# Reordering the node and edge pipelines of a two-layer graph kernel: transposes, copies and filler products

### What does this kernel compute?

```python
def _layer(h, src, dst, norm, n_nodes, W, b, g, be):
    h = h @ W
    h = jax.ops.segment_sum(h[src] * norm[:, None], dst, num_segments=n_nodes) + b
    h = jnp.tanh(h)
    mu = jnp.mean(h, axis=-1, keepdims=True)
    var = jnp.mean(jnp.square(h - mu), axis=-1, keepdims=True)
    return (h - mu) * jax.lax.rsqrt(var + LN_EPS) * g + be
...
h = jnp.maximum(_layernorm(x, axis=-1), 0.0)
x = x + _L0_gnn_ref(h, ...)     # two such layers, every node has a loop to itself
h = jnp.maximum(_layernorm(x, axis=-1), 0.0)
x = x + _L1_gnn_ref(h, ...)     # edges only: h + mean of sigmoid(..) * softplus(..)
```

### What was edited?

On ScalarE, the three node copies run in the order tp3, tp2, tp1 and ahead of `node_h` (`node_out`), not behind it; the copy and the tanh of the second edge pass move from the end of a step to the start of the next; the search's `count_even` moves to the end of the step. On TensorE, tp3 is turned first and tp1 after its copy, q3 goes before q1, the product of the second edge pass goes behind the filler of the next step, and the filler is 4 products (was 2) in steps of the second edge pass and 1 (was 2) in steps with nodes alone.

```diff
 def node_copies(t):
+    if (t - 4).within(NU):
+        copy_ut(0, DA, node.s_tp3, node.s_ut3, t - 4, 4)
+    if (t - 2).within(NU):
+        copy_ut(1, DA, node.s_tp2, node.s_ut2, t - 2)
     if t.within(NU):
         copy_ut(0, DA, node.s_tp1, node.s_ut1, t)
-    if (t - 2).within(NU):
-        copy_ut(1, DA, node.s_tp2, node.s_ut2, t - 2)
-    if (t - 4).within(NU):
-        copy_ut(0, DA, node.s_tp3, node.s_ut3, t - 4, 4)
...
-def tanh2(t):
+def first_copies2(t):
     if t.within(EU + 1):
         copy_ut(2, DZ, e2.s_tp1, e2.s_ut1, t)
+def tanh2(t):
+    if t.within(EU + 1):
         tanh(e2.a2[:, t.slot], 2, fct2[:, t.slot, :, 1], e2.s_q1, e2.s_a2, t, 1 if t.number == EU else G)
...
 def step(s):          # ScalarE
     a, b = s - S1, s - S2
     relu_x(node, s, NU)
+    first_copies2(b - 1)
     node_second(s - 1)
+    tanh2(b - 1)
     relu_x(edge, a, EU)
-    count_even(s - 1)
+    node_copies(s)
     node_out(s)
-    node_copies(s)
     edge_out(a)
     out2(b)
     edge_copies(a)
...
     edge_tanhs(a)
-    tanh2(b)
+    count_even(s - 1)
...
 def node_turns(t):    # TensorE
-    c, a1 = node, t - 2
+    c, a1, a2 = node, t - 2, t - 4
+    if a2.within(NU):
+        pe.wait_ge(c.s_a2_std.sem, c.s_a2_std.upto(a2))
+        if (t - 1).within(NU):
+            pe.wait_ge(c.s_ut1.sem, c.s_ut1.upto(t - 1))
...
+        turn(c.a2[:, a2.slot], 0, DA, c.s_tp3)
     if a1.within(NU):
         pe.wait_ge(c.s_a1_std.sem, c.s_a1_std.upto(a1))
         turn(c.a1[:, a1.slot, :, 0:DA], 1, DA, c.s_tp2)
+
+def node_products(t):
+    c, a2 = node, t - 4
+    if a2.within(NU):
+        pe.wait_ge(c.s_ut3.sem, c.s_ut3.upto(a2))
     if t.within(NU):
...
         turn(c.u[:, t.c % 2], 0, DA, c.s_tp1)
...
+    if a2.within(NU):
+        if (a2 - 1).exists:
+            pe.wait_ge(c.s_x1.sem, c.s_x1.upto(a2 - 1))
+        product(1, w1z, c.s_q3, of=4)
     if t.within(NU):
         pe.wait_ge(c.s_ut1.sem, c.s_ut1.upto(t))
...
         product(0, w0, c.s_q1)
...
 def step(s):          # TensorE
...
     elif (s - S2).within(EU):
-        busy(s, 2)
+        busy(s, 4)
     elif s.within(NU):
-        busy(s, 2)
+        busy(s, 1)
+    product2(t - 1)
     node_turns(s)
```

More of the change, by code:

```diff
@@ L1008, in copies2 @@
                     copy_ut(3, DA, e2.s_tp3, e2.s_ut3, t - 2)
+            def first_copies2(t):
+                if t.within(EU + 1):
+                    copy_ut(2, DZ, e2.s_tp1, e2.s_ut1, t)
             def tanh2(t):
                 if t.within(EU + 1):
-                    copy_ut(2, DZ, e2.s_tp1, e2.s_ut1, t)
                     tanh(e2.a2[:, t.slot], 2, fct2[:, t.slot, :, 1], e2.s_q1, e2.s_a2, t, 1 if t.number == EU else G)
@@ L1130, in node_turns @@
             def node_turns(t):
-                c, a1 = node, t - 2
[L1132 to L1135, removed]
+                c, a1, a2 = node, t - 2, t - 4
[3 more added lines that the diff above has]
+                        pe.wait_ge(c.s_ut1.sem, c.s_ut1.upto(t - 1))
+                    elif (a2 - 1).exists:
+                        pe.wait_ge(c.s_ut3.sem, c.s_ut3.upto(a2 - 1))
+                    turn(c.a2[:, a2.slot], 0, DA, c.s_tp3)
                 if a1.within(NU):
@@ L1141, in node_products @@
                 c, a2 = node, t - 4
+                if a2.within(NU):
+                    pe.wait_ge(c.s_ut3.sem, c.s_ut3.upto(a2))
+                if t.within(NU):
+                    pe.wait_ge(c.s_relu.sem, c.s_relu.upto(t))
+                    pe.wait_ge(c.s_u.sem, c.s_u.upto(t))
+                    if not a2.within(NU) and (t - 1).exists:
+                        pe.wait_ge(c.s_ut1.sem, c.s_ut1.upto(t - 1))
+                    turn(c.u[:, t.c % 2], 0, DA, c.s_tp1)
+                if a2.within(NU):
+                    if (a2 - 1).exists:
+                        pe.wait_ge(c.s_x1.sem, c.s_x1.upto(a2 - 1))
+                    product(1, w1z, c.s_q3, of=4)
                 if t.within(NU):
                     pe.wait_ge(c.s_ut1.sem, c.s_ut1.upto(t))
[L1144 to L1149, removed]
                     if (t - 3).exists:
@@ L1152, in node_products @@
                     product(0, w0, c.s_q1)
[L1153 to L1157, removed]
             def node_second(t):
@@ L1225, in first2, with product2 @@
                     turn(e2.u[:, t.c % 2], 2, DZ, e2.s_tp1, m)
+            def product2(t):
+                if t.within(EU + 1):
                     pe.wait_ge(e2.s_ut1.sem, e2.s_ut1.upto(t))
@@ L1228, in first2 @@
                         pe.wait_ge(e2.s_a2.sem, e2.s_a2.upto(t - 1))
-                    product(2, w1e, e2.s_q1, m)
+                    product(2, w1e, e2.s_q1, 1 if t.number == EU else G)
             def fetch(s):
@@ L1247, in busy @@
                     pe.wait_ge(node.s_ut1.sem, node.s_ut1.upto(s - 1))
-                if (s - 5).exists:
-                    pe.wait_ge(node.s_ut3.sem, node.s_ut3.upto(s - 5))
                 for _ in range(n if s.number != 0 else 0):
```

### Where does the old version spend its time?

The page is one execution under the profiler, slowest core; times in us unless marked ns, Lnnn a source line. Parts: engine busy times, 40 slices in busy tenths (PEclk is TensorE's granted clock), DMA queues, the critical chain, the costliest instruction groups (busy, mean ns, idle before and its releaser), DMA issues.

```text
span 2695.3 us, 56917 instructions
## 1 busy us (share of the span) xinstructions
PE 2222.6 (82%) x12878; PEld 1775.3 (66%) x12878; DVE 2116.5 (79%) x9938; ACT 2084.8 (77%) x6438; POOL 1195.3 (44%) x1489
## 2 busy tenths in 40 slices
PE   3888878889888888888888888888888888688985
PEld 2777757666666666766666666666666666576764
DVE  6777779998999999878777777776888887466664
ACT  2778859998999999876666666667888888477775
POOL 0000046766776765033333333320666661066665
PEclk9888879999999999888888878889999999699897
DMA  5232224444444444334444444443677774366663
GB/s 169 86 100 89 70 73 129 142 124 131 134 140 125 142 126 139 103 119 128 135 134 131 135 133 136 136 130 101 178 198 193 193 198 133 85 163 163 165 161 92
DMA packets 441327, 361.19 MB, mean 134 GB/s; under 512 B 273621, under 2 KB 428528, under 8 KB 441028
## 3 DMA queue, kind: packets, MB, share of 16 engines
q1 hardware_dynamic: 409591, 327.13, 40.0%
q0 software_dynamic: 31584, 32.51, 6.0%
HBM read 220.67 MB, written 161.66 MB: 142 GB/s over the span
## 4 chain that ended last, share of the span: by engine, by line
ACT 39%; PE 38%; DVE 13%; issue 8%; DMA 1%; SPq 1%; DVEq 0%; POOL 0%; ACTq 0%; POOLq 0%
PE q L1097 21%; ACT node_h L906 9%; PE tp L1092 8%; ACT ut L894 6%; ACT node_a L899 4%; PE tp L1251 4%; ACT node_u L920 3%; ACT e_h L906 2%; ACT ud L928 2%; ACT edge_u L920 2%; PE q L1303 2%; ACT edge_h L906 2%; ACT sums L1029 1%; ACT L1082 1%; DVE sums L1754 1%
## 5 line engine op out<-in xcount | busy, mean ns | idle before, releaser
L894 ACT COPY ut<-tp 97x512 f32<-97x512 f32 (+1 forms) x836 | 464.6, 588 | 202.5 <-PE tp L1092 200.9
L1251 PE MATMUL tp<-ut,ident 97*128 97x512 f32 x1074 | 546.3, 646 | 0.0
L899 ACT ACTIVATE node_a<-q,rstd_all 128x96 f32<-128x96 f32 x1568 | 406.7, 347 | 70.8 <-PE q L1097 70.0
L1092 PE MATMUL tp<-ident,node_a 128*97 128x128 f32 x1568 | 260.2, 291 | 166.5 <-ACT ut L894 164.2
L1733 DVE SCALAR_TENSOR_TENSOR node_x<-q,rstd_all,node_x 128x96 f32<-128x96 f32 x784 | 243.7, 311 | 168.3 <-PE q L1097 168.3
L1097 PE MATMUL q<-w,ut 97*128 97x96 f32 x2354 | 316.9, 278 | 37.3 <-ACT ut L894 36.4
L1092 PEld LDWEIGHTS tp<-ident,node_a 128*97 128x97 f32 x1568 | 199.9, 172 | 203.7 <-ACT ut L894 161.1
L1251 PEld LDWEIGHTS tp<-ut,ident 97*128 97x128 f32 x1074 | 205.5, 205 | 179.8 <-issue 179.8
L906 ACT ACTIVATE node_h<-node_x,node_nb,rstd_all 128x96 f32<-128x96 f32 x784 | 304.3, 478 | 24.8 <-DVE node_nb L1662 24.4
L1097 PEld LDWEIGHTS q<-w,ut 97*128 97x128 f32 x2354 | 290.8, 194 | 49.3 <-ACT ut L894 44.6
L1097 PE MATMUL q<-w1z,ut 97*128 97x96 f32 x1962 | 283.1, 289 | 44.5 <-ACT ut L894 44.5
(11 more groups left out here) (289 smaller groups left out, 4586.7 us busy)
## 6 DMA issues: line engine op xcount, KB each, us to landing
node_x<-in_x_dram SPq DMA_DIRECT2D x392, 192.0 KB, 3.3
out_dram<-node_o SPq DMA_DIRECT2D x196, 192.0 KB
sum_tab<-sums SPq DMA_DIRECT2D x98, 192.0 KB, 1.9
hs<-h_src SPq DMA_DIRECT2D x98, 192.0 KB, 3.2
xd<-src_rows SPq DMA_DIRECT2D x25, 512.0 KB, 3.9
z_src<-edge_a SPq DMA_DIRECT2D x49, 196.0 KB, 2.9
z_dst<-ad SPq DMA_DIRECT2D x49, 196.0 KB, 3.0
zs<-z_src SPq DMA_DIRECT2D x49, 196.0 KB, 2.5
```

The source lines that it names most:

```text
L894: nc.scalar.copy(ut[0:n, k if to is None else to, :], TPS[k][0:n, :]).then_inc(ready.sem, 1)
L899: i = nc.scalar.activation(to[:, g, 0:D], qv(k, g), ACT.Tanh, scale=scale[:, g:g + 1])
L1092: i = pe.transpose(TPS[k][0:n, g * P:(g + 1) * P], rows[:, g, :], ident[:, :])
L1251: pe.matmul(TPS[0][:, :], ident[0:DA, :], ut[0:DA, 0, :], start=True, stop=True)
```

### How fast was the old version?

| | us |
|---|---|
| median of 3 runs (2697.75 to 2706.63) | 2701.15 |
| the profiled execution | 2697.05 |
| its span | 2695.3 |
| busy: PE, DVE, ACT, POOL | 2222.6, 2116.5, 2084.8, 1195.3 |
| search steps: starts of two `node_a` tanhs in a row | 229.85, 240.70 |
| steps of the first edge pass: ACT `node_h` on the chain of waits | 791.83, 806.47, 821.27 |
| steps of the second edge pass: PE turns of `node_u` | 1503.79, 1519.73, 1531.40, 1544.02 |
| node steps with held rows: PE turns of `node_u` | 2142.91, 2150.25, 2157.53 |

### What happened to the run time?

Slower: a run takes 16.8% more time than it did.

The changed kernel takes 3154.86 us (3147.43 to 3156.33), the kernel before 2699.45 us on the same chip: a ratio of 1.1677, 95% interval [1.1646, 1.1707]. That is 455 us slower. The profiled execution has a span of 3154.5 us.

A forecast was written before the change was run, and what follows sets the result against it. The prediction took a loop of handoffs, no engine, to bound the steps: about 25 us lost in held rows, 20 in search, at best 10 gained in the second edge pass; 2738 us expected, between 2665 and 2790.

The forecast's parts named there:

- longer loops of handoffs: Node steps with held rows and search steps: longer chains of waits between engines lose about 25 us and about 20 us.
- First edge pass: First edge pass: ScalarE is full and one wait between two copies is replaced by another, so no change.
- Second edge pass: Second edge pass: 13.1 us a step against 13.3 on average, more filler holding the clock; 10 us less at best.
- Held rows: Node steps with held rows: VectorE's next norm waits for late node_h; 7.8 us against 7.3, about 25 us lost.
- the forecast loop: Held rows: node_o to second-norm scale 3.33 us, turn, copy, turn, copy some 2.7, node_h with handoffs; 7.8 us.
- The clock may dip there: Node steps: half the filler goes, so TensorE's clock may dip; no size given.
- Search: Search steps: TensorE's lookup waits for the counting; 11.8 us against 10.9, about 20 us lost over 25 steps.

### Why was the prediction wrong?

The prediction was 2738 us, between 2665 and 2790, from longer loops of handoffs. The direction held, the size did not: 3154.86 us. The main cause of the measured outcome is TensorE's granted clock. `node_h` behind the copies, and the rest of the new order, gather TensorE's idle time into longer pieces (in the first edge pass 2.21 us a step in front of the edge copies, where the kernel before had two waits of 1.09 and 0.77). The clock then falls to 1.2 GHz in part of most steps, and products and filler take up to twice as long: five filler products 7.44 us instead of 4.48. This is shown by the run that did nothing but add filler products in those gaps: 2755.39 us instead of 3154.86, with the clock of both edge passes and the held rows at 1.00.

- First edge pass, said to see no change, since ScalarE is full and one wait replaces another: this is the step that failed. It grew from 712 to 898 us, the largest share. The reckoning of handoffs at full clock was right (713.5 us with the gap filled), but it took the clock of 1.00 as given and never asked how long TensorE would stand idle in one piece. The move of `node_h` alone, made in the kernel before, brought the pass to 902 us at a clock of 0.76.
- Second edge pass, said to reach 13.1 us a step because more filler would hold the clock at 1.00: the filler was put where TensorE was busy anyway, and a gap of 2.20 us stayed elsewhere in the step. The clock was 0.82, no better than the 0.84 before, and the longer filler now ran partly at half speed on the loop: 760 us. With filler in the gap as well it was 1.00 and 629 us, which is 13.0 a step where the 644 us before are 13.3, so the sum was right for full clock. With the counts put back to 2 it was 636 us at 0.84: at that clock the longer filler alone is this stage's loss.
- Held rows, said to take 7.8 us a step by VectorE's norm waiting for `node_h`: at full clock, with filler in the gap, the stage took 373.9 us where it took 351.1, and 351.1 us go with 7.28 us a step, so 7.75 us. The chain of waits there is the forecast loop, so the mechanism and its size were right. But it is 23 of 455 us: in the changed kernel the stage took 430 us at a clock of 0.76. "The clock may dip there" stood in the prediction, without a price.
- Search, said to go from 10.9 to 11.8 us a step because the lookup waits for the counting: after, the first lookups of two steps start at 245.62 and 259.25 us, 13.6 us apart. The wait was right: the lookup starts 0.10 us after the counting (`count_even`) ends, in the changed kernel and also with the filler counts put back, while VectorE's last operation in front of it ended 0.34 and 1.04 us before. The size was about three times too small. Of the 1.8 us that were missing, 1.4 are the first half of the lookup, which runs at half speed behind a wait of 2.23 us (3.00 us against 1.57 for the second half). The stage grew by 56 us; with filler in the gaps of the other products it stayed at 328 us and at the clock of before, 0.88. That the counting's new place makes all of this is read from the traces; no run put it back alone.

With all gaps but the search's filled, the stages change by +51, +1.5, -15 and +23 us, where +20, 0, -10 and +25 were forecast. That 2755 us lie so close to the 2738 forecast is in part luck, as the search alone was off by 31 us and the run carries more filler than the change. What was missing is some 400 us that go with TensorE's gaps.

That it is not the amount of work that decides is shown by two pairs. In the kernel before and in the one with `node_h` moved alone, TensorE has the same instructions in the first edge pass (3900 and 3895 in the windows), at 0.98 and 0.76. In the held rows, one of two filler products moved into the gap brings 0.89 to 1.00 with the same 1929 instructions. That the longest piece counts, and not the sum of the waits, is argued: the held rows before stood idle 52 of 351 us, in pieces of at most 0.94 us, at a clock of 1.00, and 2.21 us are the same share, 15%, of the 14.9 us step in which the clock first fell. Which length of gap is too long is not known from these runs.

The Trainium skill, "TensorE: Matmul & The Clock Gate", section "A second HAM failure mode: psum-queue depth-cycling", reports a kernel in which TensorE idles so often for short times between groups of matmuls that its clock swings between the two levels. This case's trace agrees in kind: 2.21 us of idle time a step, 0.76 of the full clock.

### What carries over to other kernels?

When a change moves a piece of work on another engine, list TensorE's waits of one step before and after, one by one: the longest single wait may count for more than their sum, through the clock. Filler belongs where TensorE would wait, not where it is convenient; on the loop it costs its own length, and up to twice that once the clock has fallen. When a wait is taken off an engine, look for what it waits for next: moving VectorE's row sum behind the norm only put a wait for a transfer in its place. A reckoning of handoffs is worth making, but at both levels of the clock.

### What did the runs show of the hardware?

- More work made the kernel faster: two filler products a step in the gap of the first edge pass (1.91 us) took that pass from 897.6 to 713.5 us, and filler in the gaps of all steps took some 400 us off the kernel.
- Two waits of 1.09 and 0.77 us a step, as in the first edge pass before, left the clock at 1.00 in those steps; one wait of 2.21 us in the same step, with the same instructions, brought the pass to 0.76.
- The place of filler changed the clock, not its amount: in the held rows, with 1929 TensorE instructions both times, two filler products at the start of the step gave 417.7 us at 0.89, one there and one in the gap 373.9 us at 1.00.
- A store that waits holds up the loads behind it in the same queue's list: with VectorE's row sum (and so its store) later, VectorE waited 156.7 us for the next held rows, and this stage took 456.2 us against 429.8.
- Undoing the move that costs 14.5% by itself takes only 4.5 of the 16.8% off the whole change. The parts do not add: with `node_h` in front again, TensorE's wait in the second edge pass moved to another copy (1.88 us), at a clock of 0.71.
